# Selective attention: one stream of maxima over 32 steps instead of a burst per query block

### What does this kernel compute?

```python
att = jnp.einsum('bhid,bhjd->bhij', q, k) / jnp.sqrt(jnp.float32(hd))
...
FF = jnp.cumsum(S_shifted, axis=1)
att = att - FF[:, None]
...
keep = rank < eff_k[None, :, None]
keep = keep | jnp.eye(T, dtype=bool)[None]
att = jnp.where(keep[:, None], att, neg_inf)
y = jax.nn.softmax(att, axis=-1) @ v
```

### Which lines change?

Both batches are written out as 32 steps with 320 tiles. A plan made when the program is built gives each tile up to 5 units of the steps ahead (at most two ahead), across query blocks and batches; only step 0 keeps a burst. After a block's last unit, FF is replaced and the plan pauses for 2, 4, 6 or 8 tiles (by the new block's place in its batch). There are 1280 units in all, as before. The maxima are turned as soon as they are there. Scores of the next step's first tile are issued inside the current step where its rows are in time. Turned penalties FFT move tile by tile on SyncE's queue, each after the last use of its tile, instead of at the block's start on GpSimd's queue. The fill of kg goes from VectorE to GpSimd. Semaphore increments before each unit on VectorE and the loops fall away.

```diff
-
-    max_chunks = lambda b, s: b * 640 + 64 * tri(s // 4) + (s % 4) * 16 * (s // 4 + 1)
-    key_steps = lambda b, s: b * 160 + 16 * tri(s // 4) + (s % 4) * 4 * (s // 4 + 1)
...
+    plan, ended = [[] for _ in tiles], [-1] * NS
+    ahead = 1
+    k = 0
+    for n, (s, J) in enumerate(tiles):
+        last = J == njs[s] - 1
+        while ahead < NS:
+            room = len(plan[n]) < BUDGET
+            near_enough = ahead <= s + 1 or (ahead == s + 2 and J >= 2)
+
+            there = ahead % 4 or n >= ended[ahead - 1] + 2 * (nq(ahead) + 1)
+            if not (last and ahead == s + 1) and not (room and near_enough and there):
+                break
+            plan[n].append((ahead, k))
+            k += 1
+            if k == first_unit[ahead + 1] - first_unit[ahead]:
+                ended[ahead] = n
+                ahead, k = ahead + 1, 0
+
+    turned_at = [-1] + [min(ended[s] + 1, first_tile[s] - 1) for s in range(1, NS)]
...
+            pool.memset(kg[ROWS:P, :, :, :], 1.0).then_inc(ones_set, 1)
+            for n, (s, J) in enumerate(tiles):
+                c0 = start_of(s, J)
+                if s % 4 == 0:
+                    pool.wait_ge(fft_loaded[J], fft_count(s, J))
+                out = probs[:, n % 3, ND:GH, c0:CHUNK]
+                pool.wait_ge(t_copied, n + 1)
+                pool.tensor_tensor(out, out, FFT[:, J:J + 1, c0:CHUNK].broadcast_to([P, GH - ND, CHUNK - c0]), ALU.subtract).then_inc(t_added[1], 1)
 
...
+            def load_penalties(s):
+
+                if s:
+                    sp.wait_ge(max_done, first_unit[s])
+                for t in range(4):
+                    n_keys = (4 * nq(s) + t + 1) * P
+                    sp.dma_start(FF[:, t, 0:n_keys], FFQ[s // 4, :, t, 0:n_keys]).then_inc(ff_loaded[t], 16)
+
+            def load_turned(s, J):
+                c0 = start_of(s, J)
+                sp.dma_start(FFT[:, J, c0:CHUNK], FFK[s // 4, :, J, c0:CHUNK]).then_inc(fft_loaded[J], 16)
+
...
+            load_qk(0)
+            load_penalties(0)
+            for J in range(4):
+                load_turned(0, J)
+            load_qk(1)
+            load_v(0)
+            load_v(1)
+            load_qk(2)
+            for n, (s, J) in enumerate(tiles):
+                if J == 0 and s > 0:
                     if s + 2 < NS:
                         load_qk(s + 2)
                     if s + 1 < NS:
                         load_v(s + 1)
-                    if s > 0:
-                        store_y(s - 1)
-                store_y(NS - 1)
-            sp.wait_ge(y_stored, (NB * NS + 1) * 16)
+                if J == 2 and s > 0:
+                    store_y(s - 1)
+                for r in range(4, NS, 4):
+                    if ended[r - 1] == n - 1:
+                        load_penalties(r)
+                if s % 4 == 3 and s + 1 < NS:
+
+                    sp.wait_ge(t_added[0], n + 1)
+                    sp.wait_ge(t_added[1], n + 1)
+                    if J < njs[s + 1]:
+                        load_turned(s + 1, J)
+                    if J == 0:
+                        for new in range(njs[s], njs[s + 1]):
+                            load_turned(s + 1, new)
...
+            for n, (s, J) in enumerate(tiles):
+                c0 = start_of(s, J)
+                if n + 1 < NTL and not (J == njs[s] - 1 and turned_at[s + 1] >= n - 1):
+                    copy_scores(n + 1)
+                for part in range(2):
+                    act.wait_ge(t_added[part], n + 1)
+                act.activation(probs[:, n % 3, :, c0:CHUNK], probs[:, n % 3, :, c0:CHUNK], ACT.Exp).then_inc(exp_done, 1)
+                if J == 0 and s > 0:
+                    copy_outputs(s - 1)
+                for r in range(1, NS):
+                    if min(turned_at[r] + 1, first_tile[r] - 1) == n:
+                        maxima_rows(r)
+                if n + 1 < NTL and J == njs[s] - 1 and turned_at[s + 1] >= n - 1:
+
+                    copy_scores(n + 1)
+            copy_outputs(NS - 1)
...
+            def turn_maxima(s, turned):
+                pe.wait_ge(nm_ready, s + 1)
+                if turned > 0:
+                    pe.wait_ge(y_steps, turned * 2)
+                pe.matmul(tr_ps[0:3 * GH * 4, 0:P], nm_parts[:].rearrange("p c h -> p (c h)"), c.ident_bf[:], start=True, stop=True).then_inc(nm_turned, 1)
+
+            def scores(n, part):
+                s, J = tiles[n]
+                u, c0 = s % NKB, start_of(s, J)
+                if J == 0 and part == 0:
+                    pe.wait_ge(rows_loaded, (s + 1) * 16)
+                if n > 0:
+                    pe.wait_ge((t_added[0], t_copied)[part], n)
...
+            for k in range(first_unit[1]):
+                max_chunk(0, k)
+            turn_maxima(0, 0)
             pe.wait_ge(ones_set, 1)
+            scores(0, 0)
+            scores(0, 1)
+            for n, (s, J) in enumerate(tiles):
+                more = plan[n]
+                at_once = n + 1 < NTL and not (J == njs[s] - 1 and turned_at[s + 1] >= n)
+                if at_once:
+                    scores(n + 1, 0)
+                for u in more[0:2]:
+                    max_chunk(*u)
+                if at_once:
+                    scores(n + 1, 1)
+                for u in more[2:]:
+                    max_chunk(*u)
+                if J == 1 and s > 0:
+                    turn_outputs(s - 1, sum(turned_at[r] < n for r in range(NS)))
+                if n > 0:
+                    product(n - 1)
+                for r in range(1, NS):
+                    if turned_at[r] == n:
+                        turn_maxima(r, outputs_before(s, J))
+                if n + 1 < NTL and not at_once:
+
+                    scores(n + 1, 0)
...
+            for k in range(first_unit[1]):
+                max_chunk(0, k)
+            maxima(0)
+            subtract(0)
+            for n, (s, J) in enumerate(tiles):
+                at_once = n + 1 < NTL and not (J == njs[s] - 1 and turned_at[s + 1] >= n)
+                if at_once:
+                    subtract(n + 1)
+                for u in plan[n]:
+                    max_chunk(*u)
+                    if ended[u[0]] == n and first_unit[u[0]] + u[1] + 1 == first_unit[u[0] + 1]:
+                        maxima(u[0])
+                if J == 1 and s > 0:
+                    outputs(s - 1)
+                if n + 1 < NTL and not at_once:
+                    subtract(n + 1)
+            outputs(NS - 1)
 
 
```

More of the change, by code:

```diff
@@ L994, in selective_attention @@
     KR = ROWS + 3
-    NG, GH = 4, 4
-    NS = 4 * NG
+    GH, ND = 4, 2
+    NS = 32
     NKB = 3
-    tri = lambda k: k * (k + 1) // 2
-    max_chunks = lambda b, s: b * 640 + 64 * tri(s // 4) + (s % 4) * 16 * (s // 4 + 1)
-    key_steps = lambda b, s: b * 160 + 16 * tri(s // 4) + (s % 4) * 4 * (s // 4 + 1)
+    BUDGET = 5
+    nq = lambda s: s % 16 // 4
+    njs = [4 * (nq(s) + 1) for s in range(NS)]
+    first_tile = [sum(njs[:s]) for s in range(NS + 1)]
+    first_unit = [sum(16 * (nq(r) + 1) for r in range(s)) for s in range(NS + 1)]
+    tiles = [(s, J) for s in range(NS) for J in range(njs[s])]
+    NTL = len(tiles)
+    plan, ended = [[] for _ in tiles], [-1] * NS
[15 more added lines that the diff above has]
+    turned_at = [-1] + [min(ended[s] + 1, first_tile[s] - 1) for s in range(1, NS)]
     with ExitStack() as ctx:
@@ L1026, in selective_attention @@
         tr_ps = ps("a0_tr_ps", [P, CHUNK])
-        ff_loaded, fft_loaded = sem("ff_loaded"), sem("fft_loaded")
         ones_set = sem("ones_set")
+        ff_loaded = [sem(f"ff_loaded{t}") for t in range(4)]
+        fft_loaded = [sem(f"fft_loaded{J}") for J in range(16)]
         qk_loaded = [sem(f"qk_loaded{u}") for u in range(NKB)]
@@ L1033, in selective_attention @@
             sem("max_ready"), sem("max_done"), sem("nm_steps"), sem("nm_ready"), sem("nm_turned"), sem("nm_copied"), sem("rows_loaded"))
[L1034 to L1039, removed]
+        t_copied, exp_done, pv_done = sem("t_copied"), sem("exp_done"), sem("pv_done")
+        t_ready = [sem(f"t_ready{part}") for part in range(2)]
@@ L1040, in selective_attention @@
+        t_added = [sem(f"t_added{part}") for part in range(2)]
         o_copied, o_turned, y_steps, y_stored = sem("o_copied"), sem("o_turned"), sem("y_steps"), sem("y_stored")
-        qk_count = lambda b, s: (b * len(range(s % NKB, NS, NKB)) + s // NKB + 1) * 32
-        v_count = lambda b, s: (b * (NS // 2) + s // 2 + 1) * 16
-        buffer = lambda s, J: (key_steps(0, s) + J) % 3
+        HEADS = (range(0, ND), range(ND, GH))
         block = ctx.enter_context(nc.Block())
[L1047 to L1055, removed]
+        start_of = lambda s, J: max(0, J - 4 * nq(s)) * P
@@ L1057, in _ @@
+        fft_count = lambda s, J: (s // 16 * (4 - J // 4) + nq(s) - J // 4 + 1) * 16
+        outputs_before = lambda s, J: s if J >= 1 else s - 1
         @block.gpsimd
         def _(pool):
[L1060 to L1079, removed]
@@ L1081, in _ @@
         @block.sync
         def _(sp):
```

(129 more changed lines are left out.)

142 lines of the change are left out of this document (removed).

### What did one profiled run look like?

One profiled execution on the slowest core, in us unless ns is written; L12 is line 12 of the kernel. 1 busy time (PEld: TensorE's weight loads), 2 busy tenths in 40 slices (PEclk: granted clock), 3 DMA queues, 4 the chain that ended last, 5 costly groups with the idle time before them and its releaser, 6 DMA issues. The chain is left out here.

```text
span 5551.9 us, 64336 instructions
## 1 busy us (share of the span) xinstructions
PE 4020.4 (72%) x20677; PEld 1770.1 (32%) x20677; DVE 3225.3 (58%) x7375; ACT 2259.5 (41%) x3096; POOL 2073.5 (37%) x1287
## 2 busy tenths in 40 slices
PE   4424767747776727777867777858878999999997
PEld 2212545534464601121212111234222333333333
DVE  4413685936686846677846667733326655655651
ACT  1006353544344414454644463724213444444433
POOL 0020101021110233344533353620115877877876
PEclk9766798976898956687866787879889999999999
DMA  4640202031111332322122232018340110011002
GB/s 167 209 165 34 88 21 103 21 114 54 68 59 66 109 92 77 93 72 69 32 65 70 83 86 71 11 61 278 119 139 12 35 33 28 24 37 35 20 3 99
DMA packets 250153, 418.98 MB, mean 75 GB/s; under 512 B 37440, under 2 KB 186428, under 8 KB 238704
## 3 DMA queue, kind: packets, MB, share of 16 engines
q1 hardware_dynamic: 223456, 279.24, 16.5%
q0 software_dynamic: 24752, 135.43, 6.8%
q10 hardware_dynamic: 1632, 0.39, 0.0%
HBM read 255.85 MB, written 158.55 MB: 75 GB/s over the span
## 5 line engine op out<-in xcount | busy, mean ns | idle before, releaser
L1763 POOL TENSOR_TENSOR a_total<-a_total,a_probs 128x1024 f32<-128x1024 f32 x416 | 969.2, 2354 | 110.1 <-ACT a_probs L1808 109.2
L1079 POOL TENSOR_TENSOR a_probs<-a_probs,a_FFT 128x1024 f32<-128x1024 f32 (+1 forms) x320 | 653.7, 2044 | 931.5 <-ACT a_probs L1144 930.7
L1278 DVE CUSTOM_DVE_ANT_0 a_trash<-a_max_ps,a_FF 128x512 f32<-128x512 f32 (+3 forms) x1280 | 733.1, 607 | 210.6 <-PE a_max_ps L1183 180.6
L1808 ACT ACTIVATE a_probs<-a_t_ps 128x1024 f32<-128x1024 f32 x512 | 517.2, 1023 | 715.7 <-PE a_t_ps L1864 430.3
L1183 PE MATMUL a_max_ps<-a_kg,a_qg 96*128 96x512 bf16 (+3 forms) x1280 | 524.5, 449 | 294.6 <-DVE a_part_max L1278 177.6
L1967 DVE TENSOR_REDUCE a_part_max<-a_max_ps 128x2 f32<-128x1024 f32 x362 | 443.6, 1225 | 314.0 <-PE a_max_ps L1841 312.4
L814 PE MATMUL e_count_ps<-s_FFT,ident_bf 128*128 128x256 bf16 (+1 forms) x2976 | 432.8, 297 | 229.7 <-DVE s_FFT L883 229.7
L1163 ACT ACTIVATE a_probs<-a_probs 128x2048 f32<-128x2048 f32 (+1 forms) x320 | 528.1, 1651 | 26.8 <-ACT a_nmT L1136 22.7
L1859 PE MATMUL a_t_ps<-a_qg,a_kg 64*128 64x512 f32 x2048 | 527.5, 593 | 7.3 <-ACT a_probs L1808 4.6
L1204 PE MATMUL a_t_ps<-a_qg,a_kg 99*128 99x512 bf16 (+3 forms) x1280 | 412.6, 425 | 115.0 <-DMA a_qg<-a_nmT 102.5
L1325 DVE TENSOR_TENSOR a_probs<-a_t_ps,a_FFT 128x1024 f32<-128x1024 f32 (+1 forms) x320 | 339.5, 1061 | 260.4 <-PE a_t_ps L1204 260.2
(11 more groups left out here) (291 smaller groups left out, 5372.7 us busy)
## 6 DMA issues: line engine op xcount, KB each, us to landing
a_qg<-QS SPq DMA_DIRECT2D x32, 384.0 KB, 9.9
a_kg<-KS SPq DMA_DIRECT2D x8, 1536.0 KB, 9.3
a_vg<-V SPq DMA_DIRECT2D x12, 1024.0 KB, 13.5
a_kg<-KS SPq DMA_DIRECT2D x8, 1152.0 KB, 10.8
XT<-l_ln_xt SPq DMA_DIRECT2D x16, 512.0 KB, 2.6
p_xt<-XT POOLq DMA_DIRECT2D x16, 512.0 KB, 4.2
V<-p_v SPq DMA_DIRECT2D x8, 1024.0 KB, 6.3
QA<-p_full SPq DMA_DIRECT2D x32, 256.0 KB
```

The lines of the kernel that those rows point to most:

```text
L1079: pool.tensor_tensor(out, out, FFT[:, J:J + 1, c0:CHUNK].broadcast_to([P, 2, CHUNK - c0]), ALU.subtract).then_inc(t_added[1], 1)
L1278: dve.tensor_tensor_reduce(trash[:, k % 2, 0:w], max_ps[:, k % 2, 0:w], FF[:, t, ch * CHUNK:ch * CHUNK + w], 1.0, -BIG, ALU.subtract, ALU.max,
L1763: pool.tensor_tensor(total[:, s % 2, hs], before, probs[:, n % 3, hs], ALU.add).then_inc(added, 1)
L1808: act.activation(probs[:, n % 3, hs, :], t_ps[:, hs, :], ACT.Exp).then_inc(exp_done, 1)
```

### How fast was the old version?

| what | value |
|---|---|
| median of 3 runs | 5554.26 us (5541.62 to 5557.67) |
| profiled execution, its span | 5553.47 us, 5551.9 us |
| mean granted TensorE clock | 0.841 |
| PE, DVE, ACT, POOL busy over the whole span | 72%, 58%, 41%, 37% |
| attention: VectorE's fill of kg begins, last output tile begins | 2012.0 us, 3624.9 us |

### What was expected?

VectorE was taken to set the attention's pace where units and tiles run together; 155 + 85 + 60 + 20 − 38 = 282 us saved gives about 5270 us, 8 in 10 between 5190 and 5400.

### Did it help?

The kernel now needs 1.4% more time.

| | before | after |
|---|---|---|
| median | 5554.93 us | 5628.84 us (5620.31 to 5646.92) |
| ratio after / before | | 1.0142, 95% interval 1.0109 to 1.0175 |
| span of the profiled execution | 5551.9 us | 5618.6 us |
| attention, from its first work (fill or first unit) to its last output tile | 2012.0 to 3624.9 us | 2005.0 to 3690.7 us |
| VectorE's subtracts that waited for scores | 96 of 320 | 296 of 320 |

The change made the kernel 1.4% slower. The attention grew by 73 us (1613 to 1686), and it holds the whole difference: from its end to the end of the program it is 1926 us before and 1927 us after.

A forecast was written before the change was run, and what follows sets the result against it.

The forecast's parts named there:

- the price of a tile: Attention's dense window: 7 tiles in 25 us, so a tile with roughly four units costs 3.6 us, VectorE setting the pace.
- The sum of returns: Whole attention: 155 from moved units, 85 from maxima rows, 60 from drains, 20 from fill, minus 38, giving 282 us.
- Tiles without units: While FF is replaced, some 38 tiles leave VectorE about 1 us idle each: 38 us lost.
- TensorE's wait for the rows of maxima to land: In the attention, rows of maxima sent a step ahead return most of 98 us, say 85.
- Bursts: About 320 of 1280 units, about 255 us, step 0 keeping some 12; moving them into tiles returns about 155 us.
- The move of the fill of the key buffers' extra rows: At TensorE's start, the fill's 20.5 us goes away, returning say 20 us.
- The way to the other side: SyncE's in-order queue: late waits stall each of 32 steps about 10 us, taking 320 us, near 5590; slower overall 0.05.

### Why was the prediction wrong?

The forecast was 5270 us, 282 us faster; the kernel came out at 5628.84 us, 74 us slower. (A tile is 128 keys of one step; a unit is one TensorE product and one VectorE subtract-and-max for the row maxima; "the subtract" is VectorE taking the penalties off a tile's scores; a wide tile has 128 x 1024 scores in that subtract.)

**The main cause.** The change rewrote the order inside a tile along with the plan. Before, VectorE subtracted a tile whose scores had been issued a whole tile earlier, and TensorE was one pair of units ahead of it, so that TensorE's value product (a tile's exponentials times the values) lay beside work that VectorE had in hand. After, VectorE asks for the next tile's scores right after its last unit, while TensorE is on the value product. VectorE then idles (2.07 and 1.86 us before the two subtracts of one traced tile), and it waited before 296 of 320 subtracts, 466.7 us in all (before: 96 subtracts, 260.2 us). With only that order put back in the changed kernel it took 5391.77 us, 237 us less; with only the lead of units taken from the kernel before, that one took 5828.11 us, 275 us more. Without the order the change costs 74 us, with it the change gives 163 us.

**The step that failed: the price of a tile.** The forecast read 3.6 us for a tile with about four units from a stretch in which VectorE was busy 24.55 of 25 us, and used that pace for the new stream. But that pace was a property of the order, not only of the work. In the kernel before, a wide tile with four units takes 3.7 us from subtract to subtract (median of 144), so the reading was right there. In the changed kernel a wide tile with five units takes 5.7 us (median of 162); with the order put back it takes 4.2 us (median of 171), which is the old price and about one unit more, and in the stretch where VectorE is busy 24.40 of 25 us 6.5 tiles pass, 3.8 us each. The diff showed both halves: the subtract of tile n+1 at the start of tile n, and units issued by TensorE without the pair ahead.

**The clock made the gap wider.** Over the attention the mean granted clock was 0.75 before and 0.74 after, so the mean does not tell the kernels apart; what changed is which work met the low level. In the traced tile the clock stood at 1.00 (2.4 GHz) while TensorE did units one at a time with gaps, fell to 0.50 (1.2 GHz) as it came to the value product and scores, and was back at 1.00 at the end of that unbroken stretch. So the long work that VectorE waits for ran at the low level: the eight value products of a wide tile took 1.94 and 1.64 us there, 1.07 in the dense stretch before. In all, the value products took 330.5 us before, 411.2 in the changed kernel and 352.8 with the order put back. With every unit product done twice, the mean clock of the attention rose from 0.74 to 0.88, the value products fell to 334.3 us and the kernel took 5586.35 us, 42 us less in spite of the added work; VectorE still waited before 291 subtracts. What the clock alone is worth was not separated further. The Trainium skill, "TensorE: Matmul & The Clock Gate", section "A second HAM failure mode: psum-queue depth-cycling", tells of a kernel that cycles through PSUM banks and so idles TensorE briefly and often, with a clock that swings between its two levels. The trace agrees: within one tile a pair of score products took 1.03 us and the next pair 0.60 us.

**The sum of returns was too high as well.** With the order put back the change returned 163 us (5554.93 − 5391.77), not 282:

- Tiles without units were taken as 38 at 1 us of idle VectorE each. The plan leaves 74, and in a stretch of the kernel with the order put back ten of them pass in 25 us with VectorE busy 10.65 us, so 1.4 us each, an estimate of 106 us instead of 38. Where the plan puts units, there are mostly five to a tile instead of the forecast's four.
- TensorE's wait for the rows of maxima to land: 85 us of 98 were expected back. Up to 3500 us of the span the wait was 98.3 us before, 57.0 in the changed kernel and 54.0 with the order put back, so 41 to 44 came back.
- Bursts, a block's units done at once with no tile beside them: all but step 0's were taken to dissolve. The plan must still force units where the next block's step is due: 22, 18 and 9 in one tile, in each batch. This was read from the plan, not separated by a run.
- The move of the fill of the key buffers' extra rows from VectorE to GpSimd was sized rightly: the first unit's product starts at 2005.0 instead of 2032.8 us, and the first subtract comes 23 us earlier, against 20 in the forecast.
- A term was missing: small VectorE instructions of the row maxima take longer where they meet GpSimd's work (last section). They took 22.8 us before, 59.6 in the changed kernel and 43.8 with the order put back.

These sizes are read from rows; no run takes the missing 119 us apart.

**The way to the other side was named wrongly.** The forecast's slower case, 5590 us, was a stall of SyncE's queue, about 10 us in each of 32 steps. Its number is near by chance, its mechanism is not what happened: in the changed kernel's trace neither VectorE nor GpSimd waits for a tile of turned penalties, and the stretch with 6.1 us a tile has a DMA share of 0.00.

Busy TensorE was no guide: it rose from 1176.70 to 1268.93 us over the attention with the same 5280 products. The Trainium skill, "Trainium Kernel Development and Optimization", section "Performance Expectations", calls matmul busy time a bad metric of how close a kernel is to its roofline, since matmuls are pipelined. These two numbers agree as far as they go: busy time rose and the kernel got slower.

### What carries over to other kernels?

When a diff reschedules two engines that hand work to each other, write down for one round what each has in hand at the moment the other turns to long work; a pace read from the old trace holds only if that stock is still there. Where one engine is at its limit, look for its waits by number, not only by length: from 96 to 296 of 320 instructions waiting is the mark of a lost lead. An order is one thing made of both programs: with only VectorE's subtract put back in its place the kernel took 5633.95 us, no less than the changed kernel; with only TensorE's lead of two units put back it took 6138.54 us, 510 us more; with both, 237 us less.

### What did the hardware show?

A tiny VectorE cast of 128 × 16 elements, at most 0.25 us long in the kernel before (32 casts, median 0.17), took 5.84 us in the changed kernel:

```profile
2014.82 5.84 DVE L1291 CAST a_nm_parts<-a_neg_max 128x16 bf16<-128x16 f32 x1
```
```profile
2000.06 20.57 POOL L1072 MEMSET a_kg<- 32x24576 bf16 x1 [6.14 <-POOLq L2344]
```

It ended at 2020.66 us; GpSimd's fill, moved there by the change, ended at 2020.63. VectorE's sixteen units before the cast ran on beside the same fill (0.29 to 0.69 us each). The fill is not needed for this: of the 128 casts and subtracts of 128 × 16 elements that make the row maxima ready, 23 took over 0.3 us in the changed kernel, and each of them ended 0.02 to 0.04 us after the end of a GpSimd instruction, 22 of them after a penalty subtract. In the kernel before only six of the 128 ran into a GpSimd instruction, and took 0.25 us each. Two of the 23:

```profile
2775.12 1.63 DVE L1291 CAST a_nm_parts<-a_neg_max 128x16 bf16<-128x16 f32 x1
...
2777.20 2.25 DVE L1297 TENSOR_TENSOR a_nm_parts<-a_nm_rest,a_nm_parts 128x16 bf16<-128x16 f32 x1
```
```profile
2774.35 2.36 POOL L1079 TENSOR_TENSOR a_probs<-a_probs,a_FFT 128x1024 f32<-128x1024 f32 x1 [4.04 <-ACT a_probs L1159]
2777.06 2.35 POOL L1079 TENSOR_TENSOR a_probs<-a_probs,a_FFT 128x1024 f32<-128x1024 f32 x1 [0.35 <-ACT a_probs L1159]
```

The Trainium skill, "SBUF — State Buffer", section "SBUF: two separate sides", says that VectorE's operations in a two-port mode and GpSimd's share one pair of ports by an exclusive lock, held for a whole instruction. The ends agree with that. What this costs the kernel was not measured by a run of its own; VectorE's part of it is 59.6 − 22.8 = 37 us of busy time.
